# A banded-attention layer on eight cores: VectorE's order in the first pair of rows, and two moved GpSimd and w_out steps

## Chip, cores and metric

The kernel runs on the 8 cores of one Trainium2 chip. The metric is the device time of the slowest core, in microseconds. Each core computes its own quarter of one of two images, 32 rows of 256 tokens, and reads the other three quarters only for the group statistics.

## What is computed

```
x: (2, 128, 256, 256)                       # B, T, F, C; fp32
g = groupnorm(x, 32 groups, over T, F, 8 channels)
qkv = g.reshape(B*T, F, C) @ w_in.T + b_in  # 3*C outputs, 4 heads of 64
scores = q . k / 8, where |i - j| <= 16, else -inf
out = softmax(scores) @ v
y = x + out @ w_out.T + b_out
```

All of it is in fp32. A matmul of fp32 accuracy is made of three products of fp32r halves: high x high, high x low and low x high, where the low half is what the rounded high half leaves over.

## The kernel before

A core's 32 rows are 16 pairs of rows; a pair is 512 tokens (`RING`). Up to about 115 us (the times are those of the profile shown) the core loads the whole image once for the statistics; its own rows stay transposed in `x_raw`. Then come the weights: the high halves `w_hi` of w_in, scaled by the groups' deviations, are made by VectorE for q and by ScalarE for k and v, their low halves `w_lo` by VectorE (`w_low(n)`, n = 0, 1, 2 for q, k, v).

After that a loop runs over the pairs. Each engine has a hand-written list of steps, executed strictly in order, and semaphores tie the lists together. TensorE's list for pair t is: v of t, the output product of t-2, the scores of t, the weighing (probabilities by v) of t-1, then q and k of t+1. VectorE's is: turn v of t into `v_sb`, take y of t-2 out of PSUM and add the residual, add the mask to the scores, find the peaks and subtract them, make the low half of the previous pair's output (`o_low`), and twice, once for each row of the pair, sum the exponentials, invert, normalise (`prob<-prob,total`, L1208) and transpose into `probT` (L1215). ScalarE rounds x to its high half, makes the exponentials, and copies q, k and outputs out of PSUM. GpSimd, in `x_low(t)`, subtracts the mean (two TENSOR_SCALAR into `x_centred`, L952) and then the high half (one TENSOR_TENSOR into `xT`, L956), two pairs ahead; and in `residual(t)` (L943) it adds the output bias to the residual that SP has loaded into the place of pair t. SP's list loads residuals and stores results; the load of residual t waits from t = 2 on for residual addition t-2.

The first pair has steps of its own. Its q and k are projected together in `project_first`, product by product, as the weights arrive. Then VectorE makes the low weights of v, copies the upper lanes of the first q (`keep_q_first`, L1114; ScalarE copies the lower ones), adds the carried bias to `b_out` (L1246) and makes the low half `wo_lo` of w_out (L1248). TensorE's v product of the first pair writes into the banks that held q, tile by tile, so each tile waits for both copies of that tile (`first_q_kept[m]`). Masking, peaks and subtraction go by rows there (`lower_by_rows`, L1128 to L1140). k of pair 1 is written into the score banks once both rows are masked, and v of pair 1 into the q banks once ScalarE has copied q of pair 1 (L819), which in ScalarE's list alternates with the exponentials of the first pair. `wo_lo` is first read by the output product of pair 0, in TensorE's third round.

## Time and profile before

| what | us |
|---|---|
| median of 3 runs (371.0 to 372.04) | 371.38 |
| the profiled execution | 372.81 |
| its span on the slowest core (core 1) | 371.3 |
| spans of the 8 cores | 369.2 to 371.3 |
| TensorE busy on core 1 | 311.0 (84%) |
| VectorE busy | 275.7 (74%) |
| ScalarE busy | 202.7 (55%) |
| GpSimd busy | 144.1 (39%) |

The rows below are of core 1 unless they name another core. PE is TensorE, PEld its weight loads, DVE VectorE, ACT ScalarE, POOL GpSimd, SP the engine that issues DMAs. In a timeline, like instructions that follow one another are merged (xN); the first number is the start in us from the span's start, the second the time from the first start to the last end. An idle time before an instruction stands in brackets with what ended it, where it is long enough to be listed. Matmuls are pipelined, and their ends are modelled.

### The profile page before, as it was taken

To read this page: it belongs to the slowest core of one execution; us is meant where nothing else is said; L and a number is where in the kernel's file an instruction comes from. 1 tells how busy PE (TensorE), PEld (TensorE's weight loads), DVE (VectorE), ACT (ScalarE), POOL (GpSimd) and SP (SyncE) were. 2 spreads that over 40 slices of the span, in tenths; PEclk is the share of its full clock that TensorE was granted. 3 is DMA by queue.
4 is the path that set the end of the run, shared out by engine and by line. 5 is a ranking of instruction groups with operands and counts; after the bars stand their busy time and mean duration, and the time that the engine had idled before them with its cause. 6 is when DMAs were issued, how large, how long until landed. Compare 5 with 4: busy or idle time off the path is not lost.

```text
span 371.3 us, 11063 instructions; the slowest of 8 cores (369.2 to 371.3 us)
## 1 busy us (share of the span) xinstructions
PE 311.0 (84%) x4370; PEld 265.6 (72%) x4370; DVE 275.7 (74%) x522; ACT 202.7 (55%) x425; POOL 144.1 (39%) x111
## 2 busy tenths in 40 slices
PE   0086635137979999999999999999999999999997
PEld 0074434125967778988889888898888988889886
DVE  0097668599777898877686876868768687788895
ACT  0099999698437556365362643626346173460660
POOL 1010010010013997827447283562936639253011
PEclk9999975556798999999999999999999999999999
DMA  7999999999980310404133040441404314061006
GB/s 188 324 342 362 342 332 346 316 331 333 333 264 19 101 58 2 104 14 116 45 72 98 20 116 25 93 90 28 115 4 114 77 42 114 3 171 56 7 4 171
DMA packets 23075, 52.82 MB, mean 142 GB/s; under 512 B 1136, under 2 KB 18288, under 8 KB 22256
## 3 DMA queue, kind: packets, MB, share of 16 engines
q1 hardware_dynamic: 23024, 52.12, 46.8%
q8 instruction: 35, 0.57, 0.7%
q14 instruction: 16, 0.13, 0.2%
HBM read 43.72 MB, written 8.39 MB: 140 GB/s over the span
## 4 chain that ended last, share of the span: by engine, by line
PE 64%; DMA 16%; issue 8%; DVE 5%; SPq 3%; ACT 3%; DVEq 0%; ACTq 0%
PE ring L436 44%; DMA stat_ring<-in_x_rest 11%; PE ps_y L436 11%; PE ps_o L436 8%; DMA unit_mine<-in_unit 5%; SPq L387 3%; PE ring L453 1%; ACT x_raw L752 1%; ACT w_lo L768 1%; DVE prob L1208 1%; DVE v_sb L1169 1%; DVE total L1204 1%; DVE probT L1215 0%; DVE peak L1133 0%; DVE score L1128 0%
## 5 line engine op out<-in xcount | busy, mean ns | idle before, releaser
L436 PE MATMUL ring<-xT,w_hi 128*128 128x512 f32 x384 | 122.5, 403 | 0.2 <-DVE v_sb L1169 0.2
L436 PEld LDWEIGHTS ring<-xT,w_hi 128*128 128x128 f32 x384 | 70.1, 189 | 20.9 <-issue 4.8
L1025 DVE BATCH_NORM_STATS2 lane_stat<-stat_ring 128x6 f32<-128x256 f32 (+1 forms) x214 | 60.1, 365 | 33.0 <-DMA stat_ring<-in_x_own 20.3
L436 PE MATMUL ring<-xT,w_lo 128*128 128x512 f32 x192 | 75.0, 397 | 0.0
L956 POOL TENSOR_TENSOR xT<-x_centred,xT 128x1024 fp32r<-128x1024 f32 x15 | 35.9, 2396 | 79.7 <-ACT xT L793 79.1
L848 ACT ACTIVATE oT<-ps_o 128x1024 fp32r<-128x1024 f32 x14 | 14.4, 1028 | 81.3 <-PE ps_o L436 81.3
L952 POOL TENSOR_SCALAR x_centred<-x_raw,neg_mean 128x512 f32<-128x512 f32 x30 | 54.7, 1830 | 5.6 <-DVE xT L1099 5.6
L819 ACT ACTIVATE q_apart<-ring,bq 64x512 f32<-64x512 f32 x62 | 42.1, 681 | 2.1 <-PE ring L436 1.4
L453 PE MATMUL ring<-unit_mine,stat_ring 128*128 128x128 f32 x128 | 20.9, 301 | 25.9 <-DMA unit_mine<-in_unit 18.8
L436 PE MATMUL ps_y<-wo_hi,oT 128*128 128x256 f32 x224 | 42.6, 282 | 0.0
L436 PEld LDWEIGHTS ring<-xT,w_lo 128*128 128x128 f32 x192 | 36.1, 188 | 8.8 <-issue 0.3
L768 ACT ACTIVATE w_lo<-stat_ring,minus_first 128x256 fp32r<-128x256 f32 (+1 forms) x84 | 37.4, 447 | 5.3 <-DMA stat_ring<-in_x_rest 5.1
L943 POOL TENSOR_TENSOR x_raw<-x_raw,b_out 128x1024 f32<-128x1024 f32 x16 | 38.3, 2398 | 4.5 <-DMA x_raw<-in_x_own 4.4
L453 PEld LDWEIGHTS ring<-unit_mine,stat_ring 128*128 128x128 f32 x128 | 15.5, 155 | 31.0 <-issue 31.0
L436 PEld LDWEIGHTS ps_y<-wo_hi,oT 128*128 128x128 f32 x224 | 35.6, 189 | 0.7
L793 ACT ACTIVATE xT<-x_raw,neg_mean 128x512 fp32r<-128x512 f32 x32 | 21.4, 715 | 25.4 <-PE ring L436 25.4
L436 PE MATMUL ring<-k_sb,q_apart 128*64 128x64 f32 x1024 | 33.4, 224 | 0.0
L436 PE MATMUL ps_o<-probT,v_sb 32*64 32x64 f32 (+1 forms) x1992 | 32.7, 219 | 0.7 <-DVE probT L1215 0.7
L436 PEld LDWEIGHTS ring<-k_sb,q_apart 128*64 128x64 f32 x1024 | 31.2, 138 | 2.9 <-issue 1.1
L436 PEld LDWEIGHTS ps_o<-probT,v_sb 32*64 32x64 f32 x1992 | 30.5, 133 | 2.2 <-issue 1.2
L436 PE MATMUL ps_y<-wo_lo,oT 128*128 128x256 f32 x112 | 31.7, 283 | 0.0
L1120 DVE TENSOR_TENSOR score<-ring,mask 128x1024 f32<-128x1024 f32 x14 | 17.1, 1223 | 17.1 <-PE ring L436 17.1
(123 smaller groups left out, 449.7 us busy)
## 6 DMA issues: line engine op xcount, KB each, us to landing
stat_ring<-in_x_rest SPq DMA_DIRECT2D x3, 4096.0 KB, 24.3
stat_ring<-in_x_own SPq DMA_DIRECT2D x2, 4096.0 KB, 22.6
x_raw<-in_x_own SPq DMA_DIRECT2D x16, 512.0 KB, 6.3
out<-x_raw SPq DMA_DIRECT2D x13, 512.0 KB
stat_ring<-in_x_rest SPq DMA_DIRECT2D x3, 2048.0 KB, 22.2
stat_ring<-in_x_rest SPq DMA_DIRECT2D x12, 512.0 KB, 22.5
out<-x_raw SPq DMA_DIRECT2D x5, 256.0 KB
w_in<-in_w_in_t SPq DMA_DIRECT2D x1, 512.0 KB, 13.7
```

What stands on the lines that cost most here:

```text
L387: sp.dma_start(quad(q), quad_source(q)).then_inc(quad_in[q], 16)
L436: return pe.matmul(o, l, r, start=start, stop=stop)
L453: last = pe.transpose(ring[:, done % (2 * KH), P * j:P * (j + 1)], slot(piece)[:, TT * pair + j, P * k:P * (k + 1)], unit)
L768: act.activation(trash(done)[:, 0:UNITS[u] * GS].rearrange("p (j c) -> p j c", c=GS), slot(piece)[:, :, first:first + GS], function, bias= ...
L793: last = act.activation(xT[:, t % 2, 0, k, HALO:HALO + RING], x_raw[:, t, k], ACT.Identity, bias=neg_mean[:, k:k + 1])
L819: last = act.activation(q_apart[lanes, m, :, e], ring[lanes, QV.start + m].rearrange("p (a b) -> p a b", b=QB), ACT.Identity, bias=bq[lane ...
L848: act.activation(heads_out(t)[:, 0], ps_o[:], ACT.Identity).then_inc(ohi_made, 1)
L943: pool.tensor_tensor(residual_of(t), residual_of(t), b_out[:].unsqueeze(1).broadcast_to([P, TT, C]), ALU.add).then_inc(res_made, 1)
L952: last = pool.tensor_scalar(x_centred[:, k], x_raw[:, t, k], neg_mean[:, k:k + 1], None, ALU.add)
L956: pool.tensor_tensor(xT[:, h, 1, :, tokens], x_centred[:], xT[:, h, 0, :, tokens].bitcast(F32), ALU.subtract).then_inc(xlo_made, 1)
L1025: last = dve.bn_stats(lane_stat[:, u, g].rearrange("p e s -> p (e s)"), slot(piece)[:, :, first:first + GS])
L1120: dve.tensor_tensor(score[:], ring[:, KS].rearrange("p s (a b) -> p (s a) b", b=KB), mask[:].rearrange("p (a b) -> p a b", b=KB), ALU.add) ...
```

## The change

Five things move, and nothing is added or left out of the computation:

- VectorE makes the low weights of v in two halves, one ahead of each of its two copies of the first q.
- TensorE's first v product takes, for each tile, the four products with the high weights first and then the two with the low ones; it waits for the high weights of v at its start, and for the low ones only ahead of the first low product. In `project_first` the k products wait for each half of the high weights instead of both.
- VectorE's copy of the first halo columns (`wrap_first(0)`) moves between the last two steps of the inverse root.
- VectorE's low half of w_out moves from the end of the preparation to pair 1, between `o_low(0)` and the normalisation.
- GpSimd's residual addition of pair 0 moves behind `x_low(3)`, directly ahead of that of pair 1. All later ones keep their places.

```diff
                         if start and not keys:
                             pe.wait_ge((first_half_high, xhi_made)[k], 1)
-                            pe.wait_ge(w_high_made[0], k + 1)
+                        if start:
+                            pe.wait_ge(w_high_made[keys], k + 1)
...
                 part(0, w_hi, 0, start=True)
-                pe.wait_ge(w_high_made[1], KH)
                 pe.wait_ge(first_wrapped[0], 1)
...
+            def project_first_v():
+                tokens = slice(0, RING)
+                for m in range(KH):
+                    cols = slice(2 * C + P * m, 2 * C + P * (m + 1))
+                    pe.wait_ge(first_q_kept[m], 2)
+                    if m == 0:
+                        pe.wait_ge(w_high_made[2], KH)
+                    for k in range(KH):
+                        for part in range(2):
+                            mm(ring[:, QV.start + m], w_hi[:, k, cols], xT[:, 0, part, k, tokens],
+                               start=(k, part) == (0, 0), stop=False)
+                    if m == 0:
+                        pe.wait_ge(w_made, 3)
+                    for k in range(KH):
+                        last = mm(ring[:, QV.start + m], w_lo[:, k, cols], xT[:, 0, 0, k, tokens],
+                                  start=False, stop=k == KH - 1)
+                last.then_inc(v_done, 1)
...
             for t in range(LAST):
-                project_v(t)
+                if t == 0:
+                    project_first_v()
+                else:
+                    project_v(t)
...
                 if t + 2 < PAIRS:
                     x_low(t + 2)
-                residual(t)
+                if t == 1:
+                    residual(0)
+                if t >= 1:
+                    residual(t)
...
                 then(6, dve.tensor_tensor(newton[:], newton[:], variance[:], ALU.mult))
+                dve.wait_ge(xhi_made, 1)
+                wrap_first(0)
                 then(7, dve.scalar_tensor_tensor(out=rstd[:], in0=newton[:], scalar=1.5, in1=rough[:],
                                                  op0=ALU.add, op1=ALU.mult))
...
             finish()
-            dve.wait_ge(xhi_made, 1)
-            wrap_first(0)
             w_low(0)
             w_low(1)
             x_low_first()
-            w_low(2)
-            keep_q_first()
+            w_low(2, (0,))
+            dve.wait_ge(apart_cleared, 1)
+            dve.wait_ge(bq_made, 1)
+            keep_q_first(0)
+            w_low(2, (1,))
+            keep_q_first(1)
             dve.wait_ge(bias_carried, 1)
             dve.wait_ge(b_out_in, 16)
             dve.tensor_tensor(b_out[:], ps_bias, b_out[:], ALU.add).then_inc(bias_added, 1)
-            dve.wait_ge(wo_high_made, 1)
-            dve.tensor_tensor(wo_lo[:], w_out[:], wo_hi[:].bitcast(F32), ALU.subtract).then_inc(wo_split, 1)
...
                 if t >= 1:
                     o_low(t - 1)
+                if t == 1:
+                    dve.wait_ge(wo_high_made, 1)
+                    dve.tensor_tensor(wo_lo[:], w_out[:], wo_hi[:].bitcast(F32), ALU.subtract).then_inc(wo_split, 1)
```

The line numbers differ between the two kernels from the first added line on. VectorE's list between the low half of x (ended by the COPY of its halo columns) and the turning of the first v (v_sb), before:

```order
L1094 COPY xT<-xT 128x2x16 [waits xlo_made]
L1089 SCALAR_TENSOR_TENSOR w_lo<-w_in,rstd,w_hi 128x256 [waits w_high_made2]
L1089 SCALAR_TENSOR_TENSOR w_lo<-w_in,rstd,w_hi 128x256
L1114 TENSOR_SCALAR q_apart<-ring,bq 64x16x32 [waits apart_cleared,bq_made,q_done]
L1114 TENSOR_SCALAR q_apart<-ring,bq 64x16x32 [waits q_done]
L1246 TENSOR_TENSOR b_out<-ps_y,b_out 128x256 [waits bias_carried,b_out_in]
L1248 TENSOR_TENSOR wo_lo<-w_out,wo_hi 128x512 [waits wo_high_made]
L1169 STREAM_TRANSPOSE v_sb<-ring 128x2x16x32 [waits v_done]
```

And the same place of the changed kernel:

```order
L1118 COPY xT<-xT 128x2x16 [waits xlo_made]
L1112 SCALAR_TENSOR_TENSOR w_lo<-w_in,rstd,w_hi 128x256 [waits w_high_made2]
L1134 TENSOR_SCALAR q_apart<-ring,bq 64x16x32 [waits apart_cleared,bq_made,q_done]
L1112 SCALAR_TENSOR_TENSOR w_lo<-w_in,rstd,w_hi 128x256 [waits w_high_made2]
L1134 TENSOR_SCALAR q_apart<-ring,bq 64x16x32 [waits q_done]
L1268 TENSOR_TENSOR b_out<-ps_y,b_out 128x256 [waits bias_carried,b_out_in]
L1189 STREAM_TRANSPOSE v_sb<-ring 128x2x16x32 [waits v_done]
```

The first q copy has moved ahead of the second low-weight operation, and w_out's low half is gone from here.

GpSimd's list from the centring of pair 2 to that of pair 4, before (`x_raw<-x_raw,b_out` is a residual addition, the first one for pair 0):

```order
L952 TENSOR_SCALAR x_centred<-x_raw,neg_mean 128x512
L956 TENSOR_TENSOR xT<-x_centred,xT 128x2x512 [waits centred,xhi_made]
L959 COPY xT<-xT 128x4x16 [waits xlo_made]
L943 TENSOR_TENSOR x_raw<-x_raw,b_out 128x1024 [waits bias_added,residual_in0]
L952 TENSOR_SCALAR x_centred<-x_raw,neg_mean 128x512 [waits xlo_made]
L952 TENSOR_SCALAR x_centred<-x_raw,neg_mean 128x512
L956 TENSOR_TENSOR xT<-x_centred,xT 128x2x512 [waits centred,xhi_made]
L959 COPY xT<-xT 128x4x16 [waits xlo_made]
L943 TENSOR_TENSOR x_raw<-x_raw,b_out 128x1024 [waits residual_in1]
L952 TENSOR_SCALAR x_centred<-x_raw,neg_mean 128x512 [waits xlo_made]
```

And of the changed kernel:

```order
L970 TENSOR_SCALAR x_centred<-x_raw,neg_mean 128x512
L974 TENSOR_TENSOR xT<-x_centred,xT 128x2x512 [waits centred,xhi_made]
L977 COPY xT<-xT 128x4x16 [waits xlo_made]
L970 TENSOR_SCALAR x_centred<-x_raw,neg_mean 128x512 [waits xlo_made]
L970 TENSOR_SCALAR x_centred<-x_raw,neg_mean 128x512
L974 TENSOR_TENSOR xT<-x_centred,xT 128x2x512 [waits centred,xhi_made]
L977 COPY xT<-xT 128x4x16 [waits xlo_made]
L961 TENSOR_TENSOR x_raw<-x_raw,b_out 128x1024 [waits bias_added,residual_in0]
L961 TENSOR_TENSOR x_raw<-x_raw,b_out 128x1024 [waits residual_in1]
L970 TENSOR_SCALAR x_centred<-x_raw,neg_mean 128x512 [waits xlo_made]
```

The two residual additions of 1024 columns now stand back to back.

VectorE's list in pair 1, from the masking to the first sums, of the changed kernel; before, it was the same without the row of `wo_lo`:

```order
L1140 TENSOR_TENSOR score<-ring,mask 128x1024 [waits s_done,exp_done]
L1179 TENSOR_REDUCE peak<-score 128x16 [waits s_masked]
L1160 TENSOR_TENSOR score<-score,peak 128x512 [waits peak_found]
L1160 TENSOR_TENSOR score<-score,peak 128x512
L1196 TENSOR_TENSOR oT<-ps_o,oT 128x1024 [waits ohi_made]
L1296 TENSOR_TENSOR wo_lo<-w_out,wo_hi 128x512 [waits wo_high_made]
L1224 TENSOR_REDUCE total<-prob 128x8 [waits exp_done]
```

So w_out's low half is now made behind the first pair's output and ahead of this pair's sums.

## Rows read from the trace of the kernel before

**Rows 1.** Busy time by stretch: length, then PE, PEld, DVE, ACT, POOL, clock, DMA:

```profile
115.00:117.00 2.00, 2.00 (x10) 1.57 (x9) 1.83 (x7) 1.98 (x5) 0.00 (x0) 0.96 0.00 0
...
150.00:360.00 210.00, 209.66 (x3499) 181.25 (x3502) 162.78 (x219) 100.35 (x158) 105.41 (x61) 1.00 0.28 67
```

**Rows 2.** Chain of waits: start us, us, what:

```profile
148.42 2.87 PE ps_y L436 x24
151.30 2.02 PE ring L436 x64
153.31 2.02 PE ps_o L436 x128
```

**Rows 3.** PE timeline: start us, us, instructions, [idle before <-releaser]:

```profile
126.06 0.70 PE L436 MATMUL ring<-xT,w_hi 128*128 128x512 f32 x2 [0.24 <-DVE v_sb L1169]
...
133.38 0.70 PE L436 MATMUL ring<-xT,w_hi 128*128 128x512 f32 x2
...
134.95 2.08 PE L436 MATMUL ring<-k_sb,q_apart 128*64 128x64 f32 x64
137.72 2.09 PE L436 MATMUL ps_o<-probT,v_sb 32*64 32x64 f32 x128 [0.69 <-DVE probT L1215]
```

**Rows 4.** DVE timeline, first pair:

```profile
118.87 0.96 DVE L1089 SCALAR_TENSOR_TENSOR w_lo<-w_in,rstd,w_hi 128x256 fp32r<-128x256 f32 x2 [0.29 <-issue]
...
122.85 1.91 DVE L1248 TENSOR_TENSOR wo_lo<-w_out,wo_hi 128x512 fp32r<-128x512 f32 x1 [1.10 <-ACT wo_hi L900]
...
129.78 1.32 DVE L1140 TENSOR_TENSOR score<-score,peak 128x512 f32<-128x512 f32 x1
...
132.11 2.00 DVE L1208 TENSOR_TENSOR prob<-prob,total 128x512 f32<-128x512 f32 x1
...
136.86 0.71 DVE L1215 STREAM_TRANSPOSE probT<-prob 128x512 f32<-128x512 f32 x1
```

**Rows 5.** POOL timeline, same stretch and on into the second pair:

```profile
118.47 3.12 POOL L952 TENSOR_SCALAR x_centred<-x_raw,neg_mean 128x512 f32<-128x512 f32 x2 [5.62 <-DVE xT L1099]
...
128.15 2.41 POOL L956 TENSOR_TENSOR xT<-x_centred,xT 128x1024 fp32r<-128x1024 f32 x1 [0.21 <-POOL x_centred L952]
...
131.16 2.40 POOL L943 TENSOR_TENSOR x_raw<-x_raw,b_out 128x1024 f32<-128x1024 f32 x1
...
137.30 2.39 POOL L956 TENSOR_TENSOR xT<-x_centred,xT 128x1024 fp32r<-128x1024 f32 x1 [0.21 <-POOL x_centred L952]
...
140.01 2.41 POOL L943 TENSOR_TENSOR x_raw<-x_raw,b_out 128x1024 f32<-128x1024 f32 x1
...
150.01 2.40 POOL L956 TENSOR_TENSOR xT<-x_centred,xT 128x1024 fp32r<-128x1024 f32 x1 [3.53 <-ACT xT L793]
```

**Rows 6.** DVE timeline, second pair:

```profile
141.24 2.33 DVE L1140 TENSOR_TENSOR score<-score,peak 128x512 f32<-128x512 f32 x2
143.50 1.21 DVE L1176 TENSOR_TENSOR oT<-ps_o,oT 128x1024 fp32r<-128x1024 f32 x1
145.06 0.69 DVE L1204 TENSOR_REDUCE total<-prob 128x8 f32<-128x512 f32 x1 [0.35 <-ACT prob L839]
...
148.64 0.69 DVE L1208 TENSOR_TENSOR prob<-prob,total 128x512 f32<-128x512 f32 x1
```

**Rows 7.** ACT timeline, first pair:

```profile
131.85 1.38 ACT L819 ACTIVATE q_apart<-ring,bq 64x512 f32<-64x512 f32 x2
...
135.11 1.34 ACT L793 ACTIVATE xT<-x_raw,neg_mean 128x512 fp32r<-128x512 f32 x2 [0.58 <-PE ring L436]
```

**Rows 8.** DMA issues of the page: KB each, median us to landing:

```profile
x_raw<-in_x_own SPq DMA_DIRECT2D x16, 512.0 KB, 6.3
```

**Rows 9.** PE timeline of core 0, first v tile:

```profile
120.56 0.71 PE L436 MATMUL ring<-xT,w_hi 128*128 128x512 f32 x2 [0.24 <-DVE q_apart L1114]
```

**Rows 10.** POOL, then DVE timeline, the last two residuals:

```profile
331.79 5.21 POOL L943 TENSOR_TENSOR x_raw<-x_raw,b_out 128x1024 f32<-128x1024 f32 x2 [4.35 <-DMA x_raw<-in_x_own]
...
331.93 2.81 DVE L1208 TENSOR_TENSOR prob<-prob,total 128x512 f32<-128x512 f32 x1
```

More of the change, by code:

```diff
@@ L588, in project_k @@
                     turned_product(t, KS.start + m, KH + m, slice(0, RING)).then_inc(k_done, 1)
+            def project_first_v():
[15 more added lines that the diff above has]
+                last.then_inc(v_done, 1)
             def project_v(t, tiles=range(KH)):
-                if t == 0:
-                    pe.wait_ge(w_made, 3)
                 if t >= 2:
@@ L597, in project_v @@
                 for m in tiles:
-                    if t == 0:
-                        pe.wait_ge(first_q_kept[m], 2)
                     if t == 1:
@@ L1081, in finish, with w_low @@
                 then(6, dve.tensor_tensor(newton[:], newton[:], variance[:], ALU.mult))
+                dve.wait_ge(xhi_made, 1)
+                wrap_first(0)
                 then(7, dve.scalar_tensor_tensor(out=rstd[:], in0=newton[:], scalar=1.5, in1=rough[:],
                                                  op0=ALU.add, op1=ALU.mult))
-            def w_low(n):
+            def w_low(n, some=range(KH)):
                 dve.wait_ge(w_high_made[n], KH)
-                for k in range(KH):
+                for k in some:
                     src, hi, lo = w_in[:, k, W_PARTS[n]], w_hi[:, k, W_PARTS[n]].bitcast(F32), w_lo[:, k, W_PARTS[n]]
@@ L1090, in w_low @@
                                                     op0=ALU.mult, op1=ALU.subtract)
-                last.then_inc(w_made, 1)
+                if some[-1] == KH - 1:
+                    last.then_inc(w_made, 1)
             def wrap_first(h):
@@ L1104, in x_low_first, with keep_q_first @@
                 wrap_first(1)
-            def keep_q_first():
-                dve.wait_ge(apart_cleared, 1)
-                dve.wait_ge(bq_made, 1)
+            def keep_q_first(m):
                 lanes = slice(D, 2 * D)
-                for m in range(KH):
-                    dve.wait_ge(q_done, m + 1)
-                    dve.tensor_scalar(q_apart[lanes, m, :, 1], ring[lanes, m].rearrange("p (a b) -> p a b", b=QB),
-                                      QSCALE, bq[lanes, m:m + 1], ALU.mult, ALU.add).then_inc(first_q_kept[m], 1)
+                dve.wait_ge(q_done, m + 1)
+                dve.tensor_scalar(q_apart[lanes, m, :, 1], ring[lanes, m].rearrange("p (a b) -> p a b", b=QB),
+                                  QSCALE, bq[lanes, m:m + 1], ALU.mult, ALU.add).then_inc(first_q_kept[m], 1)
             def mask_scores(t):
```

## The prediction

> **What bounds the kernel now.** I read the busy times by stretch first, then the chain of waits, then each engine's timeline where TensorE stands still. From 150 us to 360 us TensorE is busy for 209.66 of 210.00 us [rows 1]: the steady loop over the pairs is TensorE's own work, and nothing that VectorE or GpSimd gains there can move the end. All that this change can touch lies between the statistics and the second pair, about 115 to 153 us. There TensorE stands still twice for longer than 0.1 us. In the chain of waits the scores of a pair pass straight to the next product: the 64 score matmuls that begin at 151.30 are followed at 153.31, 2.01 us later [rows 2]. So the largest prize is the gap behind the second set of scores: they begin at 134.95, their follower could begin at 134.95 + 2.01 = 136.96, and it begins at 137.72, released by VectorE's probT transpose [rows 3]. That is 0.76 us by starts (0.69 by the modelled ends). The other gap, at 126.06 behind v_sb, is 0.24 us [rows 3].
>
> The reason stands in two timelines side by side. VectorE's subtraction of the peaks takes 1.32 us at 129.78 and ends at 131.10; GpSimd's tensor_tensor of 2.41 us began at 128.15 and ended at 130.56, so VectorE ended 0.54 us behind it. The normalisation at 132.11 takes 2.00 us and ends at 134.11; GpSimd's residual addition ran from 131.16 to 133.56, and VectorE ended 0.55 us behind it [rows 4, 5]. Undisturbed, the same normalisation takes 0.69 us [rows 6]. VectorE's operations with two inputs in SBUF thus wait until a GpSimd tensor_tensor ends, and then do their work.
>
> **The change, part by part.**
>
> First residual later. GpSimd's 2.40 us at 131.16 no longer stand before the first pair's normalisation. This goes from 2.00 to 0.69 us, 1.31 us less. Behind it lie 3.46 us of VectorE work up to the end of the transpose (134.11 to 136.86 + 0.71 = 137.57 [rows 4]), so the transpose ends at about 136.26, and TensorE hears of it 0.15 us later (137.57 to 137.72), at 136.4; it can come at 136.96 and no longer waits. The gain is therefore not 1.31 us but the whole gap, 0.76 us. What is late next is TensorE itself, with 0.5 us to spare. GpSimd does the centring of pair 3 in the freed place; the subtraction behind it must still wait for ScalarE's high half, which begins at 135.11 and takes 1.34 us [rows 7], so it begins at about 136.6, the two residual additions at about 139.3 (2.71 us behind it, as 137.30 and 140.01 [rows 5]), and they end near 144.1 at the earliest. Pair 0's residual is not read before the third round of VectorE's loop, behind the output product that ends at about 151 us [rows 2]: 9 us of cover. SP's load of the third residual waits for this addition, now until 141.7; it lands 6.3 us later [rows 8], at 148, and is read 2.71 us behind the subtraction of 150.01, so some 4 us of cover are left. If they were gone, it would first delay GpSimd, not TensorE. No store stands behind that load before 151 us.
>
> Low half of w_out later. In the first pair it takes 1.91 us at 122.85 and holds up the v transpose, behind which TensorE waits 0.24 us [rows 3, 4]. That wait goes, and VectorE's masking starts with the end of the scores, some 0.15 us earlier. But this is not kept: TensorE's second v tile at 133.38 needs ScalarE's copy of q, which ends at 131.85 + 1.38 = 133.23 [rows 3, 7], ScalarE is held by the exponential of the subtraction that ends at 131.10, and this one by GpSimd's tensor_tensor from 128.15, which neither part moves. TensorE comes 0.2 to 0.4 us sooner and stands still just that much longer ahead of 133.38. I count it at nothing, with 0.25 us as the upper end.
>
> Low weights of v half ahead of q. On the core shown it frees the first q copy by at most one w_lo operation, half of 0.96 us [rows 4], and puts the same time ahead of the second, for which TensorE has six matmuls of cover (133.38 to 134.95, 1.57 us [rows 3]). On core 0 TensorE stands 0.24 us at this copy [rows 9]. Either way what is won here meets the same 133.38 and stays there: nothing. If the cover were gone, it would cost 0.48 us. The split of the v product into high matmuls ahead of the low ones keeps the count of 12, and the waits per half of the k weights, like the halo copy between two steps of the root, lie where TensorE is busy for 2.00 of 2.00 us [rows 1]: nothing.
>
> Low half of w_out in pair 1. It now lies between o_low and the sums of pair 1. Followed up: the peaks' subtraction came 3.67 us behind the transpose (137.57 to 141.24 [rows 4, 6]), so it now begins at 136.26 + 3.67 = 139.93, finds the first residual (139.3 to 141.7) ahead of it, and ends its two halves at about 142.25 and 142.85, against 143.57 before. o_low takes 1.21 us [rows 6], to 144.0; there w_out's low half meets the second residual, which gets its turn near 142.6 and ends near 145.05, and ends itself 0.55 us later at 145.6. The sums of pair 1 start at about 145.5 instead of 145.06 [rows 6], while TensorE's weighing of this pair comes at 153.31 - 0.76 = 152.55 [rows 2]. From the sums to the last normalisation it is 3.58 us (145.06 to 148.64 [rows 6]), so 149.1, and the transpose is through at 149.1 + 0.69 + 0.1 + 0.71 = 150.6, 1.9 us ahead of TensorE. The output product that reads the low half starts at 148.42 - 0.76 = 147.66 [rows 2], 2 us behind it. Cost: nothing, as long as that normalisation comes ahead of GpSimd's next subtraction, which follows TensorE and moves from 150.01 to about 149.3 [rows 5]. This is the narrowest point: 0.2 us.
>
> The sum: -0.76 + 0 + 0 + 0, rounded to -0.75 us. The profiled execution took 372.81 us (371.3 of span and 1.5 around it) and would take 372.06; it lies 1.4 us above the median of the runs, 371.38, and the gain does not depend on that, since all of it lies behind the statistics. From the median: 370.65 us (370.63 unrounded).
>
> **The rivals.**
>
> A, the collision in pair 1. If the normalisation comes behind GpSimd's subtraction of 149.3, it waits to 149.3 + 2.40 + 0.55 = 152.25, the transpose adds 0.1 + 0.71, and with 0.15 us to TensorE the weighing starts at 153.2 instead of 152.55: 0.65 of the 0.75 us are given back, 371.3 us. For it: the margin of 0.2 us, made of five estimated steps. Against it: GpSimd's centring behind the second residual is itself pushed back by w_out's low half, and its subtraction with it.
>
> B, the same collision for another reason: GpSimd's one-input tensor_scalar holds VectorE too. Then the first normalisation of pair 1, at about 146.6, waits for the centring that starts near 145.6 and takes 1.56 us (half of 3.12 [rows 5]), to 147.2 + 0.55, loses 0.5 us, and the second one is surely behind 149.3: 371.3 us again. Against it: VectorE's two low-weight operations from 118.87 ran in 0.96 us inside GpSimd's two tensor_scalar of 3.12 us from 118.47 [rows 4, 5]; held to the end of the first of them, they would have ended beyond 120. The Trainium skill ("SBUF — State Buffer", section "Who interferes with whom") has this rival as its rule: a VectorE instruction with two SBUF inputs contends with any GpSimd instruction that reads SBUF, and whichever issues first keeps the shared pair for its whole length. By that rule the trace agrees for tensor_tensor (2.00 against 0.69 us) and not for tensor_scalar (0.96 us for two).
>
> C, slower. In A, VectorE is not served when the subtraction ends, but only behind the residual that starts 2.71 us after it: 149.3 + 2.71 + 2.40 + 0.55 + 0.81 + 0.15 = 155.9, TensorE 3.35 us late against 152.55, and the kernel 2.6 us slower, 374.0 us. It decides from the moment that GpSimd wins twice in a row. Against it: at 331.79 two residuals stand back to back, and VectorE's normalisation from 331.93 takes 2.81 us, to 334.74, which is 0.55 us behind the first of them (331.79 + 2.40 = 334.19) and far ahead of the end of the second at 337.00 [rows 10].
>
> D, more than forecast: the subtraction at 129.78 also escapes its wait (1.32 against 0.69 us), because GpSimd's chain slips, and TensorE keeps the 0.25 us of w_out and some 0.1 us at q: -1.1 to -1.2 us, 370.2 us. Against it: nothing in the change touches GpSimd's queue ahead of 131.16.
>
> E, the change does not do what it says: the first pair's normalisation meets something else and its transpose still ends at 137.57. Then 371.4 us.
>
> **How the numbers follow.** Forecast 0.54 (370.65 us), A 0.22 (371.3), B 0.08 (371.3), C 0.04 (374.0), D 0.08 (370.2), E 0.04 (371.4). The forecast's own bounds are -0.5 to -1.0 us, and the three runs of before lie from 371.0 to 372.04, so a median of a few runs is itself open by some 0.4 us. The range from 369.9 to 371.7 takes in the forecast, A, B and E with that, and leaves out C and the edge of D. About 0.3%, 1.1 us, is what a measurement can tell from no change; a gain beyond it needs D or a lucky median (0.13), a loss needs C or an unlucky one (0.06), and 0.81 is left for neither.
>
> **What would show it.** Right: the first pair's normalisation at about 0.7 to 0.85 us, no idle time on TensorE ahead of the first weighing, a longer one ahead of the second v tile of pair 1 (0.2 to 0.4 us), and w_out's low half stretched beyond a microsecond in pair 1. Wrong by A or B: a normalisation of over 2 us in pair 1 (by B both of them stretched) and idle time ahead of the second weighing. Wrong by D: no wait ahead of the second v tile. Wrong altogether: idle time of TensorE beyond 160 us that was not there before.

## The result, and the profile after

The changed kernel takes 373.95 us (median of four runs, 373.42 to 374.3), the kernel before 371.4 us beside it (371.0 to 372.04): ratio 1.0055, 95% interval 1.0033 to 1.0077. By the ratio it is slower by 2 us (by its interval 1.2 to 2.9), about half a per cent; the two medians lie 2.55 us apart. Forecast was 370.65 us in a range up to 371.7. The profiled execution took 374.23 us with a span of 372.7 us. All rows of the changed kernel in this section are of core 1, the slowest beside core 0. Since every core enters the projection at a slightly different time, I compare across kernels by distances from one event, the start of VectorE's variance step: it starts at 112.89 us on core 1 before and at 112.09 us after. In the experiments further down the cores of one die often ran at a lower granted clock than the others (about 0.93 against 0.95), and the slowest core sets the time of a launch; so beside each whole-time ratio stands the distance from the variance step to the last matmul, in the one profiled execution, on cores that kept the usual clock.

TensorE's waits between 116 and 360 us of the changed kernel (us in total, times, longest):

```profile
PE ring L436 <- ACT q_apart L837: 2.0, 2, 1.7
PE ps_o L436 <- DVE probT L1235: 0.6, 1, 0.6
PE ring L436 <- DVE score L1148: 0.2, 1, 0.2
```

And where they lie on TensorE's timeline:

```profile
136.01 2.09 PE L436 MATMUL ps_o<-probT,v_sb 32*64 32x64 f32 x128
...
152.23 2.09 PE L436 MATMUL ps_o<-probT,v_sb 32*64 32x64 f32 x128 [0.61 <-DVE probT L1235]
...
161.84 0.70 PE L436 MATMUL ring<-xT,w_hi 128*128 128x512 f32 x2 [1.71 <-ACT q_apart L837]
...
287.50 0.70 PE L436 MATMUL ring<-xT,w_hi 128*128 128x512 f32 x2 [0.25 <-ACT q_apart L837]
```

The wait for probT ahead of the first weighing, 0.69 us [rows 3], is gone: the row of 136.01 has no idle time. The 0.24 us behind v_sb [rows 3] have become 0.2 behind the masking of the scores. Three others have come: 0.61 us ahead of the second weighing, and 1.71 and 0.25 us ahead of v tiles of pairs 3 and 11, both behind ScalarE's copies of q. They make 2.57 us, and lie where the kernel before showed 209.66 busy microseconds of 210.00 [rows 1]; now it is

```profile
150.00:360.00 210.00, 207.44 (x3459) 179.17 (x3456) 163.54 (x219) 99.15 (x156) 103.58 (x60) 1.00 0.27 67
```

2.22 us less. (The kernel before has in this stretch a wait of its own, 0.34 us at 359.60 behind the last probT; in the changed kernel it falls at 360.69, just outside.) Adding up on this core, in us from the variance step: the first weighing comes at 23.92 (before 24.83), the second at 40.14 (40.35, the timeline's 153.24), the v tile of pair 3 at 49.75 (48.16), the last matmul at 257.30 (255.38). So 0.91 us are won, 0.7 of them lost at the second weighing, 1.8 more at the v tile, and 0.33 on the rest of the way: +1.92 us in all. On the other cores the last matmul comes at 255.31 to 255.42 before and at 257.19 to 257.6 after, so this is no matter of one core.

What VectorE does in the two pairs (timeline; to be read against [rows 4, 6]):

```profile
131.16 0.69 DVE L1228 TENSOR_TENSOR prob<-prob,total 128x512 f32<-128x512 f32 x1
...
138.92 5.22 DVE L1160 TENSOR_TENSOR score<-score,peak 128x512 f32<-128x512 f32 x2
...
145.20 0.68 DVE L1296 TENSOR_TENSOR wo_lo<-w_out,wo_hi 128x512 fp32r<-128x512 f32 x1
...
149.37 1.89 DVE L1228 TENSOR_TENSOR prob<-prob,total 128x512 f32<-128x512 f32 x1
...
156.94 1.29 DVE L1160 TENSOR_TENSOR score<-score,peak 128x512 f32<-128x512 f32 x2
```

What GpSimd does in the meantime [rows 5]:

```profile
138.37 5.21 POOL L961 TENSOR_TENSOR x_raw<-x_raw,b_out 128x1024 f32<-128x1024 f32 x2
143.58 3.73 POOL L970 TENSOR_SCALAR x_centred<-x_raw,neg_mean 128x512 f32<-128x512 f32 x2
148.32 2.40 POOL L974 TENSOR_TENSOR xT<-x_centred,xT 128x1024 fp32r<-128x1024 f32 x1 [1.01 <-ACT xT L811]
```

The first pair's normalisation, at 131.16, takes 0.69 us, as forecast. In pair 1 the peaks' subtraction of 2.33 us has become one of 5.22. The two halves apart, from the views of the tile and of the residual's line (ns shortest/median/longest, first to last start):

```profile
L1160 DVE TENSOR_TENSOR score<-score,peak x2: 2395/2648/2902, 138.9 to 141.2; 128x512 f32<-128x512 f32 x2
```

```profile
L961 POOL TENSOR_TENSOR x_raw<-x_raw,b_out x2: 2396/2629/2862, 138.4 to 140.7; 128x1024 f32<-128x1024 f32 x2
```

The first half runs from 138.92 for 2.40 us, to 141.32, 0.55 us behind the end of the first residual addition (138.37 + 2.40 = 140.77). By then the second addition has started (140.7), and the second half waits for that one too: 141.24 + 2.90 = 144.14, 0.56 us behind 140.72 + 2.86 = 143.58. w_out's low half finds no GpSimd tensor_tensor any more and takes 0.68 us at 145.20. The last normalisation starts at 149.37, behind GpSimd's subtraction of 148.32, and takes 1.89 us. The second weighing stands 0.61 us for that.

From there VectorE is late through the start of pair 2. ScalarE's timeline, after and then before:

```profile
157.79 1.23 ACT L857 ACTIVATE prob<-score 128x512 f32<-128x512 f32 x2 [1.98 <-DVE score L1160]
158.92 2.77 ACT L837 ACTIVATE q_apart<-ring,bq 64x512 f32<-64x512 f32 x4
```

```profile
156.99 1.24 ACT L839 ACTIVATE prob<-score 128x512 f32<-128x512 f32 x2
158.13 2.77 ACT L819 ACTIVATE q_apart<-ring,bq 64x512 f32<-64x512 f32 x4
```

In ScalarE's list of pair 2 the exponentials stand ahead of the copies of q of pair 3. The exponentials now stand 1.98 us waiting for VectorE's subtraction, the copies start 46.83 us behind the variance step instead of 45.24, and TensorE's v tile, which needs their buffers, comes 49.75 us behind it instead of 48.16: 1.59 us on both. In the kernel before this tile started at 161.05, behind copies that ended at 158.13 + 2.77 = 160.90: TensorE had no cover there at all, and no idle time either.

### The profile page after: what moved, and what is told of

It is laid out like the page before. It is cut to its first block, busy times and chain, and to the rows that moved or that the text cites. A ratio compares the mean times of both kernels' runs of the same rounds, so it can differ in the third digit from the quotient of the medians.

```text
span 372.7 us, 11066 instructions; the slowest of 8 cores (370.3 to 372.7 us)
## 1 busy us (share of the span) xinstructions
PE 309.1 (83%) x4370; PEld 262.8 (71%) x4370; DVE 277.5 (74%) x522; ACT 202.7 (54%) x425; POOL 143.5 (39%) x111
## 4 chain that ended last, share of the span: by engine, by line
PE 60%; DMA 17%; issue 10%; DVE 8%; ACT 3%; SPq 1%; DVEq 0%; ACTq 0%
PE ring L436 41%; DMA stat_ring<-in_x_rest 12%; PE ps_y L436 9%; PE ps_o L436 8%; DMA unit_mine<-in_unit 5%; PE ring L453 1%; DVE prob L1228 1%; ACT q_apart L837 1%; ACT x_raw L770 1%; ACT w_lo L786 1%; DVE total L1224 1%; DVE score L1160 1%; DVE lane_turned L1054 1%; PE ring L497 1%; SPq L387 1%
## 5 line engine op out<-in xcount | busy, mean ns | idle before, releaser
L970 POOL TENSOR_SCALAR x_centred<-x_raw,neg_mean 128x512 f32<-128x512 f32 x30 | 53.7, 1800 | 5.6 <-DVE xT L1123 5.6
L453 PE MATMUL ring<-unit_mine,stat_ring 128*128 128x128 f32 x128 | 20.8, 299 | 26.3 <-DMA unit_mine<-in_unit 19.1
L770 ACT ACTIVATE x_raw<-ring 128x512 f32<-128x512 f32 x32 | 29.7, 1136 | 0.0
```

The lines of the kernel that those rows point to most:

```text
L453: last = pe.transpose(ring[:, done % (2 * KH), P * j:P * (j + 1)], slot(piece)[:, TT * pair + j, P * k:P * (k + 1)], unit)
L770: act.activation(x_raw[:, n // KH, n % KH].rearrange("c (p j) -> c j p", j=TT), ring[:, n % (2 * KH)].rearrange("c (j p) -> c j p", j=TT), ...
L970: last = pool.tensor_scalar(x_centred[:, k], x_raw[:, t, k], neg_mean[:, k:k + 1], None, ALU.add)
```

## Experiments

**The theory** (T): the two additions back to back hold the second half of pair 1's subtraction, GpSimd's next subtraction holds its last normalisation, and the lateness reaches TensorE twice, at the second weighing and through ScalarE's list at q of pair 3. **The rivals**: (W) w_out's low half, newly in pair 1, makes VectorE late; (O) the new order of low weights and q copies does. Each run is set against the kernel before on the same chip, both on all cores. The distance from the variance step to the last matmul, to compare with: 255.3 to 255.4 us before, 257.2 to 257.6 in the changed kernel.

### Each part alone: e1, e2, e3

e1 is the kernel before with only the first residual later:

```diff
-                residual(t)
+                if t == 1:
+                    residual(0)
+                if t >= 1:
+                    residual(t)
```

> Only the residual addition of pair 0 is moved behind the centring of pair 3; the rest is as before. Theory 1 (the two residual additions back to back hold VectorE's peak subtraction of pair 1 twice, by about 2.4 + 0.5 us each, and its delay reaches TensorE): nearly the whole loss is here, +1.5 to +2.0 us against before (ratio 1.004 to 1.0055), with an idle time of about 1.7 us on TensorE ahead of a v product in pair 3. Theory 2 (the low half of w_out in pair 1 is what pushes VectorE's last normalisation of that pair behind GpSimd's subtraction): without it the gain of the first gap stays, -0.7 us (ratio 0.998).

Measured: ratio 1.0056 [1.0028, 1.0085]; 256.9 to 257.0 us on cores 4 to 7, so +1.6 us. The first weighing comes 24.09 us behind the variance step, 0.75 us sooner. Core 5, TensorE's waits and VectorE's subtraction in pair 1:

```profile
PE ring L436 <- ACT q_apart L819: 1.7, 1, 1.7
PE ps_o L436 <- DVE probT L1218: 0.6, 1, 0.6
```

```profile
137.70 5.22 DVE L1143 TENSOR_TENSOR score<-score,peak 128x512 f32<-128x512 f32 x2
```

Both the gain and the loss are there, without w_out and without the order: T.

e2 has only w_out's low half in pair 1:

```diff
-            dve.wait_ge(wo_high_made, 1)
-            dve.tensor_tensor(wo_lo[:], w_out[:], wo_hi[:].bitcast(F32), ALU.subtract).then_inc(wo_split, 1)
             for t in range(PAIRS):
...
                     o_low(t - 1)
+                if t == 1:
+                    dve.wait_ge(wo_high_made, 1)
+                    dve.tensor_tensor(wo_lo[:], w_out[:], wo_hi[:].bitcast(F32), ALU.subtract).then_inc(wo_split, 1)
```

> Only the low half of w_out is moved into pair 1; the rest is as before. Theory 1: no loss, -0.2 to +0.2 us (ratio 1.000), w_out's low half takes about 0.7 us in pair 1 and the last normalisation of the pair still comes ahead of GpSimd's subtraction. Theory 2: most of the loss is here, +1.5 to +2 us (ratio 1.005).

Measured: ratio 1.0043 [1.0013, 1.0072], and yet 255.25 to 255.32 us on cores 4 to 7: nothing lost there (W falls). Cores 0 and 1, which set the time, lost about 3 us in the first pair. Core 0, VectorE, then GpSimd, then TensorE:

```profile
125.76 2.90 DVE L1140 TENSOR_TENSOR score<-score,peak 128x512 f32<-128x512 f32 x1
```

```profile
125.71 2.40 POOL L956 TENSOR_TENSOR xT<-x_centred,xT 128x1024 fp32r<-128x1024 f32 x1 [0.21 <-POOL x_centred L952]
```

```profile
129.41 1.08 PE L436 MATMUL ring<-xT,w_hi 128*128 128x512 f32 x2 [2.20 <-DVE score L1128]
```

VectorE's first peaks' subtraction came 0.05 us behind GpSimd's tensor_tensor and took 2.90 us instead of 0.69. In the kernel before there is a margin: on all eight cores the subtraction starts 14.70 us behind the variance step and GpSimd's tensor_tensor 15.25 to 15.29. Here the tensor_tensor comes at 14.97 to 15.01: with w_out's low half gone from VectorE, GpSimd's copy of the halo columns ahead of the centring takes 0.24 us instead of 0.50. The subtraction comes at 14.69 to 14.71 on cores 2 to 7, and the margin is 0.3 us instead of 0.56; on cores 0 and 1 it comes at 15.05 and 15.14, behind. On these two TensorE's granted clock was 0.89 from 118 to 126 us, and 1.00 on the other six: their scores, and with them the subtraction, came late.

e3 has only the order of low weights, q, v product and halo copy, with residual(t) and w_out's low half where they were before (the reverse of the diffs of e1 and e2 on the changed kernel).

> Only VectorE's order ahead of the first v product, TensorE's order in it, the waits per half of the k weights and the halo copy; residual and w_out as before. Both theories: 0 to -0.2 us (ratio 0.9995 to 1.000); the first v tile begins some 0.2 us earlier, and what is won is lost again ahead of the second v tile of pair 1.

Measured: ratio 1.0027 [1.0006, 1.0049]; 255.71 to 255.73 us on cores 5 to 7, +0.36 us, a miss, since no loss was expected. Core 5:

```profile
PE ring L436 <- DVE v_sb L1186: 0.5, 1, 0.5
...
PE ring L436 <- ACT q_apart L837: 0.3, 1, 0.3
```

The first v product, and the scores behind it, come sooner, and then TensorE waits 0.5 us behind v_sb in place of 0.24 [rows 3]. What was won is lost, as the prediction had it, but at this wait and not ahead of the second v tile of pair 1. The 0.25 us behind ScalarE's q, at 173.9 us behind the variance step, is new and belongs to the order alone; f3 takes it up. O explains that wait and not the 1.7. The three parts add up to the whole: 1.6 - 0.1 + 0.36 = 1.9 us, against 1.92.

### The way to TensorE: e4, and w_out ahead: f1

e4 is the changed kernel with ScalarE's list of pair 2 in the order of pair 1, the copies of q ahead of the exponentials:

```diff
-                if t == 1:
+                if t in (1, 2):
                     for m in range(KH):
-                        keep_q(2, m)
+                        keep_q(t + 1, m)
                     for s in range(TOGETHER):
-                        exponent(1, s)
+                        exponent(t, s)
                     for m in range(KH):
-                        keep_k(2, m)
+                        keep_k(t + 1, m)
```

> The changed kernel, but ScalarE copies q of pair 3 ahead of the exponentials of pair 2 instead of behind them (as it already does one pair earlier). Theory 1 with its second half (VectorE's delay reaches TensorE through ScalarE's list, where the q copies stand behind exponentials that wait for VectorE): the 1.7 us ahead of v of pair 3 go, and the kernel takes 1.4 to 1.8 us less than the changed one (ratio to before 1.000 to 1.002). If TensorE would have to wait there for something else as well, for instance for the masked scores, the time stays near that of the changed kernel (1.0055).

Measured: ratio 1.0055 [1.0024, 1.0085], a miss for the whole time: core 0, the slowest, stood 2.07 us in the first pair, like core 0 in e2. On cores 4 to 7 it is 255.19 to 255.42 us, 2.0 less than the changed kernel, and core 5 shows why:

```profile
PE ps_o L436 <- DVE probT L1235: 0.6, 1, 0.6
...
PE ring L436 <- ACT q_apart L837: 0.2, 1, 0.2
```

VectorE is as late as ever (0.6 us ahead of the second weighing), but the 1.7 us are gone. The lateness thus reaches TensorE through ScalarE's list.

f1 is the changed kernel with w_out's low half neither at its old place nor in pair 1, but behind the v transpose of pair 0:

```diff
                 if t == 0:
+                    dve.wait_ge(wo_high_made, 1)
+                    dve.tensor_tensor(wo_lo[:], w_out[:], wo_hi[:].bitcast(F32), ALU.subtract).then_inc(wo_split, 1)
                     lower_by_rows(t)
```

> The changed kernel with the low half of w_out taken out of pair 1 and put behind the turning of the first v, where VectorE waits about 0.8 us for the scores. The residual addition of pair 0 stays directly ahead of that of pair 1. Theory 1 (the two additions back to back are the cause, the low half of w_out only adds to it): the loss stays, from the statistics' end to the last matmul +1.5 to +1.9 us against before on an undisturbed die, with about 1.7 us of idle time ahead of v of pair 3. Theory 2 (w_out's 0.7 us make the difference at the narrow point): the loss is gone, -0.7 to -1.0 us.

Measured: ratio 1.0039 [1.0012, 1.0066]; 257.22 to 257.28 us on cores 0 to 3, the waits those of the changed kernel (core 0):

```profile
PE ring L436 <- ACT q_apart L837: 2.0, 2, 1.7
```

W has fallen a second time.

### The additions apart: f2, f4, g1, g2

f2 moves every residual one pair later, so that no two stand back to back but the last:

```diff
-                if t == 1:
-                    residual(0)
                 if t >= 1:
+                    residual(t - 1)
+                if t == LAST:
                     residual(t)
```

> The changed kernel, but every residual addition comes one pair later instead of that of pair 0 alone, so that no two stand back to back until the end. w_out's low half stays in pair 1. Theory 1: the peaks' subtraction of pair 1 is held once, not twice; no idle time ahead of the second weighing or of v of pair 3; from the statistics' end to the last matmul -0.6 to -1.0 us against before, about -2.6 us against the changed kernel. Theory 2: the loss of about 1.9 us stays.

Measured: ratio 1.0037 [1.0008, 1.0067]; 255.89 to 255.93 us on cores 2 and 3, +0.55 us where -0.6 to -1.0 was expected: a miss. The second weighing keeps the whole gain (39.4 us against 40.35), and the waits of 0.6 and 1.7 us are gone. But 221 us behind the variance step there is a new one behind ScalarE's q:

```profile
PE ring L436 <- ACT q_apart L837: 1.3, 2, 1.0
```

f4 adds to f2 the place of w_out from f1 and takes out one wait of VectorE's (f3, below).

> Every residual addition one pair later, w_out's low half behind the turning of the first v, and the repeated wait left out. Theory 1: from the statistics' end to the last matmul about -1.0 us against before (254.4 us on undisturbed cores), the first weighing 0.9 to 1.0 us earlier and no new idle time behind it; the whole time -0.7 to -1.0 us, ratio 0.997 to 0.998. Theory 2 makes no other forecast here.

Measured: ratio 1.0115 [1.0064, 1.0167], of which cores 4 and 7 stood about 2 us in the first pair as in e2; 255.49 to 255.54 us on cores 0 to 3, where 254.4 was expected: a miss again. The 0.25 us are gone, the other wait stays. Core 0, GpSimd, VectorE, ScalarE, TensorE at that place:

```profile
322.18 4.71 POOL L961 TENSOR_TENSOR x_raw<-x_raw,b_out 128x1024 f32<-128x1024 f32 x2
```

```profile
325.60 2.44 DVE L1161 TENSOR_TENSOR score<-score,peak 128x512 f32<-128x512 f32 x2
```

```profile
327.59 1.23 ACT L857 ACTIVATE prob<-score 128x512 f32<-128x512 f32 x2 [1.59 <-DVE score L1161]
```

```profile
331.64 0.71 PE L436 MATMUL ring<-xT,w_hi 128*128 128x512 f32 x2 [1.04 <-ACT q_apart L837]
```

It looks like T over again at another place: with no centring left between them, GpSimd's residuals of the last pairs come back to back too, VectorE's subtraction takes 2.44 us instead of 1.29, and its lateness goes through ScalarE's exponentials and q to TensorE.

g1 is f4 with a wait on GpSimd, so that the second of these two additions (of pair 13) starts only when VectorE's subtraction of pair 13 is through:

```diff
+                if t == LAST - 1:
+                    pool.wait_ge(s_lowered, TOGETHER * t)
                 if t >= 1:
                     residual(t - 1)
```

> As the run with both moved, with one wait more: near the end, where two residual additions again stand back to back (the one for pair 13 directly behind that for pair 12), GpSimd waits with the second until VectorE has subtracted the peaks of pair 13. Theory: the idle time of 1.04 us on TensorE at 220 us behind the variance, ahead of a v product that waits for ScalarE's q copies, is the same mechanism as in pair 2 and 3 of the changed kernel; it goes, and from the variance to the last matmul it takes 254.4 to 254.5 us on an undisturbed die, against 255.35 before; whole time -0.9 us, ratio 0.9975. If that idle time had another cause, 255.5 us stay.

Measured: ratio 0.9996 [0.9973, 1.0019], a miss for the whole time; but 254.30 to 254.50 us on six cores (core 6: 254.82), so 0.95 us less than before, and none of the three waits is left. So the wait at 221 us was T too, and the gain that the first gap offered can be kept. Core 2, however, which set the time, needs 258.01 us. Its VectorE, GpSimd and TensorE:

```profile
118.12 0.57 DVE L1115 SCALAR_TENSOR_TENSOR w_lo<-w_in,rstd,w_hi 128x256 fp32r<-128x256 f32 x1 [0.29 <-issue]
120.25 0.76 DVE L1137 TENSOR_SCALAR q_apart<-ring,bq 64x512 f32<-64x512 f32 x1 [1.56 <-PE ring L436]
121.04 2.68 DVE L1115 SCALAR_TENSOR_TENSOR w_lo<-w_in,rstd,w_hi 128x256 fp32r<-128x256 f32 x1
```

```profile
121.06 2.38 POOL L974 TENSOR_TENSOR xT<-x_centred,xT 128x1024 fp32r<-128x1024 f32 x1 [0.21 <-POOL x_centred L970]
```

```profile
123.87 0.70 PE L436 MATMUL ring<-xT,w_lo 128*128 128x512 f32 x2 [1.40 <-DVE w_lo L1115]
```

The second low-weight operation, which in the new order stands behind the first copy of q, ran into GpSimd's tensor_tensor and took 2.68 us instead of 0.57, and TensorE waited 1.40 us for it. The copy of q in front of it had waited 1.56 us for TensorE, which on this core stood at the lower clock at the time (stretches; length, PE, PEld, DVE, ACT, POOL, granted clock), unlike on core 3 (the second row):

```profile
113.00:117.00 4.00, 4.00 (x11) 3.13 (x10) 3.54 (x12) 3.97 (x10) 0.00 (x0) 0.50 0.00 0
```

```profile
113.00:117.00 4.00, 4.00 (x17) 2.51 (x16) 3.45 (x10) 3.97 (x10) 0.00 (x0) 1.00 0.00 0
```

The kernel before bears such a stretch: on its core 1 the granted clock was 0.74 from 112 to 118 us, and the first weighing came at 24.83 us like on the others.

g2 goes the other way: it leaves the residuals where the changed kernel has them, w_out as in f1 and without the one wait that f3 leaves out, and lets GpSimd wait between residual(0) and residual(1) until VectorE's subtraction of pair 1 is through:

```diff
                     residual(0)
+                if t == 1:
+                    pool.wait_ge(s_lowered, 2 * TOGETHER)
                 if t >= 1:
                     residual(t)
```

> The changed kernel with w_out's low half behind the turning of the first v, the repeated wait left out, and one wait more: GpSimd adds the residual of pair 1 only after VectorE has subtracted the peaks of pair 1; the residual of pair 0 stays where the change put it. Theory: it is not the moved addition but the second one, directly behind it, that costs: VectorE's second half of the subtraction ends about 0.7 us behind its first half instead of 2.8 us, the idle times ahead of the second weighing and of v of pair 3 go, and it takes 254.4 to 254.6 us from the variance to the last matmul (before 255.35, with the additions back to back 257.2). If the first addition alone is enough to make VectorE late, 1 us or more of the loss stays.

Measured: ratio 1.0008 [0.9979, 1.0037]; 254.35 to 254.51 us on five cores, 254.7 on two more. Core 3, VectorE and GpSimd:

```profile
138.26 3.00 DVE L1163 TENSOR_TENSOR score<-score,peak 128x512 f32<-128x512 f32 x2
...
146.29 0.85 DVE L1231 TENSOR_TENSOR prob<-prob,total 128x512 f32<-128x512 f32 x1
```

```profile
137.71 2.40 POOL L961 TENSOR_TENSOR x_raw<-x_raw,b_out 128x1024 f32<-128x1024 f32 x1
141.46 2.41 POOL L961 TENSOR_TENSOR x_raw<-x_raw,b_out 128x1024 f32<-128x1024 f32 x1 [1.35 <-DVE score L1163]
```

The one addition in front costs the subtraction 3.00 us instead of 5.22, the last normalisation passes ahead of GpSimd's subtraction (0.85 us), and none of the three waits is left. Of the 2.8 us between this and the changed kernel, the place of w_out gives nothing (f1) and the one wait 0.25 to 0.34 us (f3); the rest is the order of the additions. This is T in its plainest form: not the later place of the addition costs the time, but the second one directly behind it. Core 1, the slowest, fell at the low weights as core 2 of g1 did (258.43 us, 1.4 us behind w_lo).

### One wait less in the list: f3

VectorE pauses for about 0.4 us ahead of rows 571, 699 and 827 of its own list, as the trace counts them, 128 rows apart; the same in the kernel before, the changed kernel, e3 and f3. What stands on these rows differs with the length of the list. The changed kernel at 282 us, where the 0.25 us of 287.50 come from:

```profile
280.93 1.22 DVE L1179 TENSOR_REDUCE peak<-score 128x16 f32<-128x1024 f32 x1
282.61 1.29 DVE L1160 TENSOR_TENSOR score<-score,peak 128x512 f32<-128x512 f32 x2 [0.46 <-DVE peak L1179]
```

The reduction ends at 282.15, and nothing is wanted but its result. The new order has one row more in VectorE's list, a second wait on the same semaphore. f3 is e3 without it:

```diff
             def w_low(n, some=range(KH)):
-                dve.wait_ge(w_high_made[n], KH)
+                if some[0] == 0:
+                    dve.wait_ge(w_high_made[n], KH)
```

> The new order alone, as in the run of the order alone, with the second, repeated wait ahead of the second half of v's low weights left out: VectorE's list is one row shorter. Theory: VectorE pauses for 0.4 us at fixed places of its list, 128 rows apart, and the repeated wait moved one of these pauses onto a peak subtraction on which TensorE waits through ScalarE (0.25 us at 174 us behind the variance). Then these 0.25 us go, and from the variance to the last matmul it takes 255.4 to 255.5 us on undisturbed cores instead of 255.7. If the pause has to do with the data or with GpSimd, it stays.

Measured: ratio 1.0004 [0.9977, 1.003]; 255.33 to 255.43 us on cores 0 to 3, as before the change, and ScalarE's q is not among TensorE's waits there (core 1):

```profile
PE ring L436 <- DVE v_sb L1187: 0.5, 1, 0.5
```

With one row less, the row 699 is one that VectorE reaches while the first half of that subtraction is still running, and the pause holds up nobody. That its place goes with the position in the list is shown; why VectorE pauses is not.

### Two attempts at a version that holds on every core: h1, h2

h1 has the old order of q, h2 the new one; both have the residuals of g1, w_out of f1, and a further wait on GpSimd, so that its subtraction of pair 2 never overtakes VectorE's first peaks' subtraction (the collision of e2):

```diff
                 pool.wait_ge(centred, t)
+                if t == 2:
+                    pool.wait_ge(s_lowered, 1)
```

> The kernel before with its own order of low weights, q copies and v products; moved are only the residual additions (each one pair later, with the wait near the end) and w_out's low half (behind the turning of the first v). One wait is added: GpSimd subtracts the high half for pair 2 only after VectorE has subtracted the first row's peaks, which costs nothing where VectorE is on time. Theory: about 254.5 us from the variance to the last matmul on cores with the usual clock (before 255.35), that is 0.1 to 0.2 us behind the same kernel with the new order; and no core on which TensorE's slow stretch lasts longer loses the further 3 us that it lost with the new order, where the second half of v's low weights fell behind GpSimd's tensor_tensor. Whole time -0.8 to -1.5 us, ratio 0.996 to 0.998. If the new order were harmless, both kernels of this call give the same whole time.

> The same with the new order of low weights, q copies and v products (the repeated wait left out). Theory: 254.4 us from the variance to the last matmul on cores with the usual clock; on a core whose TensorE is slow for longer after the statistics, VectorE's second low-weight operation of v comes behind GpSimd's tensor_tensor, takes over 2.5 us instead of 0.5, and TensorE stands still for about 1.4 us ahead of the first low product of v. Since the slowest of eight cores counts, the whole time is the same as before or up to 1 us better, ratio 0.997 to 1.000, behind the other kernel of this call.

Measured: ratios 1.0008 [0.9993, 1.0023] and 1.0016 [0.9998, 1.0035]: neither beats the kernel before. On cores 6 and 7 it is 254.89 to 254.96 us and 254.72 to 254.76. The wait was expected to cost nothing, but it costs something. It holds GpSimd 0.81 us ahead of its subtraction (0.21 before), the first weighing comes at 24.4 and 24.2 us instead of 23.9, and TensorE waits behind ScalarE's q (h1, core 6):

```profile
127.20 2.41 POOL L958 TENSOR_TENSOR xT<-x_centred,xT 128x1024 fp32r<-128x1024 f32 x1 [0.81 <-DVE score L1147]
```

```profile
132.43 0.70 PE L436 MATMUL ring<-xT,w_hi 128*128 128x512 f32 x2 [0.26 <-ACT q_apart L819]
```

GpSimd has no slack at this place: its subtraction, 0.6 us later than without the wait, holds VectorE's second peaks' subtraction for longer (1.67 us in h1 against 1.35 before, core 6), and through it the copies of q. In both runs no core stands for more than 0.4 us in the first pairs, so the collisions of e2 and g1 are gone. But on cores 0 to 5 the last matmul comes at 255.9 to 257.7 us. The granted clock was lower there for a while (0.97 to 0.98 over 126 to 150 us on cores 0 to 3); how much of the loss that makes up was not taken apart.

## Why the prediction was wrong

**The bound.** That TensorE is busy for 209.66 of 210.00 us from 150 us on was read rightly, but the conclusion was wrong: "nothing that VectorE or GpSimd gains there can move the end" holds for gains only. Of what a delay there would cost it says nothing, and the cover at the v tile of pair 3 was zero.

**First residual later**, -0.76 us. Right in mechanism and size: the normalisation takes 0.69 us, the wait is gone, -0.75 us in e1. The place of the first addition was right too: it was expected at about 139.3 us, 26.4 behind the variance step, and started 26.3 behind it.

**Low half of w_out out of pair 0; low weights of v.** Counted at nothing each, and e2 on cores 4 to 7 and f3 on cores 0 to 3 lie within 0.1 us of before. Three things were missed. First, the sentence that the wait at 128.15 is one "which neither part moves", and rival D's "nothing in the change touches GpSimd's queue ahead of 131.16", are wrong: that tensor_tensor starts 15.05 us behind the variance step (127.15) instead of 15.26. The subtraction behind it ends 0.15 us sooner (128.83 + 1.32 = 130.15, 18.06 behind the step, against 18.21), the scores start 0.15 us sooner, and the first weighing gains 0.91 us in place of 0.76. So part of rival D's gain came, 0.15 us, but not by a shorter subtraction, which still takes 1.32 us; and the wait forecast ahead of the second v tile of pair 1 did not come. Second, the extra row in VectorE's list costs 0.25 us (e3 against f3). Third, both edits use up margin between VectorE and GpSimd, which some cores with a lower clock didn't have (cores 0 and 1 in e2, core 6 in f1, core 2 in g1, core 1 in g2); in the profiled run of the changed kernel no core fell behind there.

**Low half of w_out in pair 1.** This is the step that failed, and not by w_out, which took 0.68 us where over 1 us was forecast. The step said that the peaks' subtraction "finds the first residual (139.3 to 141.7) ahead of it, and ends its two halves at about 142.25 and 142.85". Only the first half passed. The second waited for the second addition and ended 32.05 us behind the variance step, where the forecast had 29.96: 2.1 us. [Rows 10] had been read as a promise that VectorE is served between two additions; they show that for one operation, and here two wanted through. g2, with the second addition behind the subtraction, takes the loss away.

**Rival A** then came about: "the normalisation comes behind GpSimd's subtraction", 149.37 against 148.32, and its price of 0.65 us at the second weighing was measured at 0.61. But A ended its account at the weighing, as did the step itself ("1.9 us ahead of TensorE", "Cost: nothing"). The normalisation's end, 2.73 us later than before behind the variance step, was not followed on through VectorE's list into pair 2, from there to ScalarE's exponentials and to the copies of q queued behind them. That is the missing term: 1.7 us (gone in e4, there in e1). The sum with it: -0.91 + 0.7 + 1.8 + 0.33 = +1.92 us.

**Rival B** stays refuted: w_out's low half, with its two inputs, took 0.68 us at 145.20, all of it inside GpSimd's two tensor_scalar (143.58 to 147.31). The rule of the Trainium skill that stood behind it ("SBUF — State Buffer", section "Who interferes with whom") again agrees for GpSimd's tensor_tensor (5.22 us for two subtractions) and not for its tensor_scalar (0.68 us). **Rival C** had the sign, and the right condition, that GpSimd wins twice in a row, but put it at the last normalisation; it happened at the subtraction, where two additions stand together. That its 374.0 us lies so near the measured 373.95 is chance: its loss of 3.35 us at the second weighing was 0.61 there, and most of the rest came later by another way. The mark set for "wrong altogether", idle time of TensorE beyond 160 us, is what the trace shows.

## What to carry to other kernels

That a bound engine never waits tells nothing of slack: where its inputs come just in time, each delay on another engine is a loss of its full size, so follow a delayed operation through every queue behind it until it meets an engine with measured idle time, not to the first consumer that still holds. Before moving an operation that excludes another engine, look at what will stand next to it: here two such operations in a row cost more than the two apart. And where two engines pass each other by a few tenths of a microsecond (0.3 in e2), look at all cores, since the slowest sets the time.

## What was not expected of the hardware

- Between two GpSimd tensor_tensor back to back VectorE got one operation with two inputs through, not two: its halves took 2.40 and 2.90 us, ending 0.55 and 0.56 us behind the first and the second addition; the second addition itself was stretched from 2.40 to 2.86 us.
- VectorE paused for about 0.4 us at rows 571, 699 and 827 of its list, whatever stood there (0.46 us of idle time at 282 us in the changed kernel); one row less in the list removed the 0.25 us that TensorE lost by it (f3).
- A core whose TensorE stood at the lower clock of 1.2 GHz for longer behind the statistics (0.50 over 113 to 117 us on core 2 of g1, 1.00 on core 3) brought VectorE's last low-weight operation to within 0.02 us of a GpSimd tensor_tensor (121.04 and 121.06) that the others precede by 1.5 us (7.43 against 8.96 us behind the variance step), and the operation took 2.68 us, though it is recorded as the earlier of the two. Such a core ended 3.5 us later behind the variance step.
